# Where the cosine products and the score masks are computed, and how the shifts travel: one change to an eight-core attention and feed-forward kernel

## The diff under test

In the layers, the cosine product goes from VectorE to GpSimd, where it stands in the slot of the unit itself, behind the division. The mask matmul goes; VectorE adds the mask while it moves the scores from PSUM to SBUF (take_score), and the maxima and the subtraction read SBUF. In the first attention, the tiles of 128 queries of a group are cut from the four heads laid end to end, so that a group's shifts are one contiguous row, sent in one transfer in place of five; a tile that crosses a border between heads is computed in pieces. Parts that only declare buffers and semaphores are left out.

```diff
@@ -107,7 +107,8 @@
 GROUP = 4
 NG = HA // GROUP
 LANE = P // GROUP
-MAXIMA = GROUP * FULL + 1
+MAXIMA = GROUP * W // P
+FIRST_ORDER = (0, 5, 9, 13, 1, 6, 10, 14, 2, 7, 11, 15, 3, 8, 12, 16, 4)
 DENS = HA * W // P
 CONSTS_A = 3 * P + KT + 1
@@ -117,6 +118,18 @@
 def head(g, i):
     return NG * i + g
+
+
+def tile_pieces(t):
+
+
+    pieces, row = [], 0
+    while row < P:
+        i, q = divmod(t * P + row, W)
+        rows = next(n for n in (P, P // 2, P // 4) if row % n == 0 and row + n <= P and q + n <= W)
+        pieces.append((i, q, row, rows))
+        row += rows
+    return pieces
 def raw_source(k, part, w_qk, w_v):
@@ -222,7 +235,7 @@
         scored, exped, masked, valued = sem("a_scored"), sem("a_exped"), sem("a_masked"), sem("a_valued")
         acc_taken = sem("a_acc_taken")
         NDMA_STACK = 16 * 2 * len(TERMS_Q)
-        NDMA_SHIFT = 16 * (GROUP + 1)
+        NDMA_SHIFT = 16
@@ -272,7 +285,8 @@
                         if terms[t] == part:
                             rows = stack[DA * t:DA * t + DA, :].rearrange("r (h n) -> r h n", h=HA)
                             src = part_scr[side, part, :, 0:n].rearrange("(h r) n -> r h n", r=DA)
-                            sp.dma_start(rows[:, heads, :], src[:, heads, :]).then_inc(stacks_in[which], 16)
+                            place = slice(which * GROUP, (which + 1) * GROUP) if side == 0 else heads
+                            sp.dma_start(rows[:, place, :], src[:, heads, :]).then_inc(stacks_in[which], 16)
             group_heads = lambda g: slice(g, HA, NG)
@@ -285,12 +299,9 @@
             for part in range(3):
                 part_to_stacks(part, 1, group_heads(1))
-            shift = qs[SHIFT_ROW:SHIFT_ROW + 1, :].rearrange("a (i g n) -> a g i n", g=NG, n=W)
             for g in range(NG):
                 sp.wait_ge(m_ready, g + 1)
-                for i in range(GROUP):
-                    sp.dma_start(shift[:, g, i, 0:FULL * P], negmt[FULL * i:FULL * (i + 1), :]).then_inc(m_in, 16)
-                sp.dma_start(shift[:, g, :, FULL * P:W], negmt[GROUP * FULL:MAXIMA, :]).then_inc(m_in, 16)
+                sp.dma_start(qs[SHIFT_ROW:SHIFT_ROW + 1, g * GROUP * W:(g + 1) * GROUP * W], negmt[:, :]).then_inc(m_in, 16)
                 if g == 0:
                     for later in range(2, NG):
                         for part in range(3):
@@ -366,7 +377,7 @@
                                         ALU.add).then_inc(rotated, 1)
             for t in range(MAXIMA):
                 dve.wait_ge(first_filled, t + 1)
-                at = t if t == MAXIMA - 1 else t % GROUP * FULL + t // GROUP
+                at = FIRST_ORDER[t]
                 ins = nc.vector.tensor_reduce(negm[:, at:at + 1], first_tile(t)[:, :], axis=AX.X, op=ALU.max, negate=True)
                 ins.then_inc(first_used if t < MAXIMA - 1 else negm_ready, 1)
             for n, (what, g, i) in enumerate(G_STEPS):
@@ -468,10 +479,10 @@
                     pe.wait_ge(g_used, n - 1)
                 if what == "max":
                     t, c = i // KC, i % KC
-                    for hd in range(GROUP) if t == MAXIMA - 1 else (t // FULL,):
+                    for hd, q, row, n_rows in tile_pieces(t):
+                        at = (g * GROUP + hd) * W + q
                         h = head(g, hd)
-                        rows, q0 = (slice(hd * OWN, (hd + 1) * OWN), FULL * P) if t == MAXIMA - 1 else (slice(0, P), t % FULL * P)
-                        last = nc.tensor.matmul(gbank(n)[rows, :], qs[0:SHIFT_ROW, h * W + q0:h * W + q0 + rows.stop - rows.start],
+                        last = nc.tensor.matmul(gbank(n)[row:row + n_rows, :], qs[0:SHIFT_ROW, at:at + n_rows],
                                                 ks[0:SHIFT_ROW, h * S + c * BANK:h * S + (c + 1) * BANK], start=True, stop=True,
                                                 skip_group_check=True)
                     last.then_inc(g_filled, 1)
@@ -489,10 +500,11 @@
                 elif in_last > 2:
                     pe.wait_ge(exped, n - 2)
                 h = head(g, hd)
+                at = (g * GROUP + hd) * W
                 dst = score_tile(n)
                 for c in range(C):
                     last = nc.tensor.matmul(dst[:, c * BANK:c * BANK + CHA], ks[:, h * S + kt * P:h * S + (kt + 1) * P],
-                                            qs[:, h * W + c * CHA:h * W + (c + 1) * CHA], start=True, stop=True)
+                                            qs[:, at + c * CHA:at + (c + 1) * CHA], start=True, stop=True)
                 last.then_inc(scored, 1)
             def pieces(kt):
@@ -537,10 +549,9 @@
                     pe.wait_ge(v_ready, 1)
                 if t >= GROUP:
                     pe.wait_ge(first_used, t - GROUP + 1)
-                for i in range(GROUP) if t == MAXIMA - 1 else (t % GROUP,):
+                for i, q, row, n_rows in tile_pieces(FIRST_ORDER[t]):
                     of_head = slice(i * LANE, i * LANE + DA)
-                    rows, q0 = (slice(i * OWN, (i + 1) * OWN), FULL * P) if t == MAXIMA - 1 else (slice(0, P), t // GROUP * P)
-                    last = nc.tensor.matmul(first_tile(t)[rows, c * BANK:(c + 1) * BANK], rest[of_head, 0, q0:q0 + rows.stop - rows.start],
+                    last = nc.tensor.matmul(first_tile(t)[row:row + n_rows, c * BANK:(c + 1) * BANK], rest[of_head, 0, q:q + n_rows],
                                             rest[of_head, 1, c * BANK:(c + 1) * BANK], start=True, stop=True, skip_group_check=True)
                 if c == KC - 1:
                     last.then_inc(first_filled, 1)
...
@@ -875,6 +886,16 @@
             pool.wait_ge(*first_over)
             nc.gpsimd.memset(prob[:, :, :], 0.0).then_inc(pool_init, 1)
+            def cosine_product(u):
+                lo, hi = tokens(chunk(u))
+                n = hi - lo
+                pool.wait_ge(raw_ready, 2 * u + 2)
+                pool.wait_ge(table_in, 16)
+                if u >= 2:
+                    pool.wait_ge(qk_ready, u - 1)
+                nc.gpsimd.tensor_tensor(rot[:, u % 2, :, 0:n], raw[:, u % 2, :, 0:n], table[:, 0:4:2, lo:hi],
+                                        ALU.mult).then_inc(cos_done, 1)
+
             def add_rotated(u):
                 n = TN[chunk(u)]
                 pool.wait_ge(cos_done, u + 1)
@@ -893,6 +914,8 @@
                     split_low(pool, k)
                 if soft is not None:
                     divide(soft)
+                if new is not None:
+                    cosine_product(new)
                 if s in A_NORMALISE:
                     g = A_NORMALISE.index(s)
                     pool.wait_ge(inv_in, 16 * (g + 1))
@@ -945,27 +968,23 @@
             for c in range(C):
                 split_high_tokens(c)
                 split_low_tokens(c)
-            nc.vector.tensor_copy(identb[:, :], ident)
             for r, special in ((0, special0), (1, special1)):
                 ins = nc.vector.tensor_copy(mask[:, r, 0:SPECIAL, :],
                                             in_reach.rearrange("p (o n) -> p o n", o=1).broadcast_to([P, SPECIAL, KB]))
                 nc.vector.tensor_copy(mask[:, r, SPECIAL, :], special)
                 ins = nc.vector.tensor_copy(mask[:, r, SPECIAL + 1:STRIP, :],
                                             in_reach.rearrange("p (o n) -> p o n", o=1).broadcast_to([P, STRIP - SPECIAL - 1, KB]))
-            ins.then_inc(dve_init, 1)
-
-            def rotate(u, which):
+            ins.then_inc(mask_ready, 1)
+            dve.wait_ge(mask_ready, 1)
+            dve.wait_ge(*first_over)
+            nc.vector.memset(pscore[:, :], 0.0).then_inc(score_cleared, 1)
+
+            def sine_product(u):
                 lo, hi = tokens(chunk(u))
                 n = hi - lo
-                if which == 0:
-                    dve.wait_ge(raw_ready, 2 * u + 2)
-                    if u >= 2:
-                        dve.wait_ge(qk_ready, u - 1)
-                else:
-                    dve.wait_ge(swapped[u % 2], 32 * (u // 2 + 1))
-                src, dst, done = ((raw, rot, cos_done), (swp, swp, sin_done))[which]
-                nc.vector.tensor_tensor(dst[:, u % 2, :, 0:n], src[:, u % 2, :, 0:n], table[:, which:4:2, lo:hi],
-                                        ALU.mult).then_inc(done, 1)
+                dve.wait_ge(swapped[u % 2], 32 * (u // 2 + 1))
+                nc.vector.tensor_tensor(swp[:, u % 2, :, 0:n], swp[:, u % 2, :, 0:n], table[:, 1:4:2, lo:hi],
+                                        ALU.mult).then_inc(sin_done, 1)
             def normalise(u):
                 lo, hi = tokens(chunk(u))
@@ -978,18 +997,26 @@
                 nc.vector.scalar_tensor_tensor(qkn[:, q:k + 1:k - q, lo:hi], rinv[:, u % 2, :, 0:n], 1e12, rot[:, u % 2, :, 0:n],
                                                ALU.min, ALU.mult).then_inc(qk_ready, 1)
-            def column_maxima(u):
-
-                some = slice(0, COLUMNS[chunk(u)])
+            def take_score(u):
+
```

(65 more changed lines are left out.)

## What the kernel has to compute

```python
def _L0_attn_ref(x, w_q, w_k, w_v, w_o):          # 16 heads of 8
    q, k = rope(x @ w_q.T), rope(x @ w_k.T)
    coefs = softmax(einsum('bqhd,bkhd->bhqk', q, k) / sqrt(8))
    coefs = where(causal, coefs, 0.0)             # masked after the softmax
    return (coefs @ v) @ w_o.T

def local_attention(q, k, v):                     # windows of 32, looks one window back
    mask = (it < jb) | (it > jb + w) | (jb == -1)
    sim = einsum('bhwie,bhwje->bhwij', bq, bk2) * 8.0
    attn = softmax(where(mask, -finfo.max, sim))

def attn_layer(x, Wqkv, qs, ksc, Wo):             # 16 heads of 64
    q, k = l2norm(q) * qs, l2norm(k) * ksc
    q = q * cos * scale + rotate_half(q) * sin * scale
    k = k * cos / scale + rotate_half(k) * sin / scale
    return local_attention(q, k, v) @ Wo

for i in range(6):
    x = attn_layer(shift_tokens(x), ...) + x
    x = ffn_layer(shift_tokens(x), ...) + x       # gated, with gelu
```

## The kernel as it stood

| what | value |
|---|---|
| time before | 829.54 us (826.83 to 839.14) |
| profiled execution: its own time | 833.43 us |
| profiled execution: span of the slowest core | 831.9 us |
| spans of the 8 cores | 819.6 to 831.9 us |
| mean granted TensorE clock of the cores | 0.941 to 0.953 |
| busy share PE / DVE / ACT / POOL | 88% / 70% / 68% / 45% |
| chain of waits by engine: PE, issue, DVE, ACT, DMA, POOL, SPq | 68%, 7%, 7%, 6%, 5%, 4%, 3% |
| POOL busy / PE busy in the stretch 240 to 400 us | 82.32 / 149.21 us of 160 |

### Profiler output for the unedited kernel

The page is one execution under the profiler, slowest core; times in us unless marked ns, Lnnn a source line. Parts: engine busy times, 40 slices in busy tenths (PEclk is TensorE's granted clock), DMA queues, the critical chain, the costliest instruction groups (busy, mean ns, idle before and its releaser), DMA issues.

```text
span 831.9 us, 30514 instructions; the slowest of 8 cores (819.6 to 831.9 us)
## 1 busy us (share of the span) xinstructions
PE 731.2 (88%) x10528; PEld 457.1 (55%) x10528; DVE 583.0 (70%) x975; ACT 567.1 (68%) x1149; POOL 371.2 (45%) x333
## 2 busy tenths in 40 slices
PE   4779898888998998989989999899989987899974
PEld 3424333345565665756656666666656665566652
DVE  4657667507987887778878877668777785567732
ACT  3304565787788787887878868688687785568723
POOL 9503123253575544555436445364453544334430
PEclk9657999999999999999999999899999998799986
DMA  3237100017565464655546546365454754335410
GB/s 101 67 65 193 56 2 2 13 30 219 173 189 153 135 186 136 189 155 132 173 130 189 156 124 171 104 188 158 130 154 113 211 138 124 93 83 168 132 34 14
DMA packets 90653, 103.64 MB, mean 125 GB/s; under 512 B 10884, under 2 KB 80516, under 8 KB 90244
## 3 DMA queue, kind: packets, MB, share of 16 engines
q1 hardware_dynamic: 90504, 101.69, 43.9%
HBM read 24.06 MB, written 1.55 MB: 31 GB/s over the span
## 4 chain that ended last, share of the span: by engine, by line
PE 68%; issue 7%; DVE 7%; ACT 6%; DMA 5%; POOL 4%; SPq 3%; DVEq 0%; ACTq 0%; POOLq 0%
PE pqk L1265 10%; PE pattn L1344 7%; PE pscore L1316 7%; PE py L1355 7%; PE pqk L1295 6%; PE a_pacc L529 4%; DMA rinv<-rinvc 4%; PE pattn L1329 3%; PE a_pG L474 3%; PE a_pS L494 3%; PE pqk L1363 2%; PE px L1363 2%; PE px L1400 2%; DVE a_halfmax L379 2%; PE px L1379 2%
## 5 line engine op out<-in xcount | busy, mean ns | idle before, releaser
L886 POOL TENSOR_TENSOR prob<-prob,rec 128x320 f32<-128x320 f32 (+2 forms) x96 | 103.2, 1074 | 296.5 <-DVE rec L1003 296.5
L882 POOL TENSOR_TENSOR rot<-rot,swp 128x640 f32<-128x640 f32 (+5 forms) x96 | 145.8, 1519 | 17.6 <-DVE swp L967 17.6
L967 DVE TENSOR_TENSOR rot<-raw,table 128x640 f32<-128x640 f32 (+5 forms) x96 | 104.4, 1087 | 26.1 <-ACT raw L1141 26.1
L442 ACT ACTIVATE a_work<-a_pS 128x544 f32<-128x544 f32 x118 | 67.6, 624 | 66.7 <-PE a_pS L494 66.6
L978 DVE SCALAR_TENSOR_TENSOR qkn<-rinv,rot 128x640 f32<-128x640 f32 (+5 forms) x96 | 86.3, 899 | 31.2 <-DMA rinv<-rinvc 28.5
L1149 ACT ACTIVATE lnss<-pqk,epsc 128x320 f32<-128x320 f32 (+5 forms) x96 | 50.1, 522 | 82.1 <-PE pqk L1295 81.3
L985 DVE TENSOR_REDUCE negm<-pscore 128x5 f32<-128x320 f32 (+2 forms) x96 | 46.0, 479 | 66.6 <-PE pscore L1316 65.8
L1265 PE MATMUL pqk<-x_high,wqk_high 128*128 128x320 f32 (+5 forms) x192 | 78.7, 410 | 14.7 <-DVE x_low L919 11.8
L379 DVE TENSOR_REDUCE a_halfmax<-a_pG 128x1 f32<-128x512 f32 x102 | 68.3, 690 | 27.1 <-PE a_pG L474 26.5
L967 DVE TENSOR_TENSOR swp<-swp,table 128x640 f32<-128x640 f32 (+5 forms) x96 | 79.0, 823 | 8.0 <-DMA swp<-raw 7.5
L1355 PE MATMUL py<-ot,wo 128*128 128x320 f32 (+4 forms) x192 | 78.6, 493 | 1.6 <-ACT ot L1175 1.6
(11 more groups left out here) (159 smaller groups left out, 1607.4 us busy)
## 6 DMA issues: line engine op xcount, KB each, us to landing
swp<-raw SPq DMA_DIRECT2D x112, 160.0 KB, 2.3
rinv<-rinvc SPq DMA_DIRECT2D x112, 160.0 KB, 2.9
vb<-va SPq DMA_DIRECT2D x52, 192.0 KB, 2.9
raw_w<-in_w_qk SPq DMA_DIRECT2D x48, 128.0 KB, 2.5
vb<-va SPq DMA_DIRECT2D x32, 128.0 KB, 2.4
raw_w<-in_w_v SPq DMA_DIRECT2D x24, 128.0 KB, 2.4
wo<-in_w_oB SPq DMA_DIRECT2D x24, 128.0 KB, 2.9
swp<-raw SPq DMA_DIRECT2D x16, 192.0 KB, 2.9
```

The lines of the kernel that those rows point to most:

```text
L442: nc.scalar.activation(prob[:, n % NPROB, :].rearrange("p (c n) -> p c n", c=C), chunks(score_tile(n)), ACT.Exp, scale=SCALE_A).then_inc(e ...
L882: nc.gpsimd.tensor_tensor(rot[:, u % 2, :, 0:n], rot[:, u % 2, :, 0:n], swp[:, u % 2, :, 0:n], ALU.add).then_inc(rotated, 1)
L886: nc.gpsimd.tensor_tensor(prob_view(u), prob_view(u), by_column(rec, u), ALU.mult).then_inc(prob_ready, 1)
L967: nc.vector.tensor_tensor(dst[:, u % 2, :, 0:n], src[:, u % 2, :, 0:n], table[:, which:4:2, lo:hi], ALU.mult).then_inc(done, 1)
```

## A guess before measuring

The prediction took TensorE to set the pace in the layers. It summed 829.5 - 14 (mask matmul) + 3 (slots that don't fit, first units) - 2 (transfers) + 2 (extra pieces) to about 818 us, range 804 to 835.

## Measured

New time over old: 1.121, so slower.

| | before | after |
|---|---|---|
| time, median | 829.54 us, with the runs made beside the change 834.34 | 928.43 us (924.09 to 932.81) |
| ratio, 95% interval | | 1.121 (1.108 to 1.134) |
| profiled execution: own time, span of the slowest core | 833.43, 831.9 us | 932.69, 931.2 us |
| first attention's end (start of its last copy), by core | 183.0 to 184.1 us | 198.0 to 199.6 us on six cores, 208.7 and 208.9 on two |
| POOL busy / PE busy, 240 to 400 us | 82.32 / 149.21 us | 107.22 / 138.25 us |

What follows compares the result with a forecast made beforehand.

Steps and rivals of the forecast that it cites:

- the strongest way to the slower side: Layers: GpSimd misses the normalisation by 0.3 us in most units, scores wait, time near 838 us; no chance of its own given.
- TensorE for the pace of the layers: Layers: TensorE sets the pace, carrying 68% of the chain of waits.
- this just fits: Layers, GpSimd: reciprocal to rotated pair takes about 4.3 us; reciprocal done at 500.2, normalisation started at 504.71 in the slot shown.
- 3 us charged for the slots where it doesn't: Layers: 3 us added for slots where GpSimd's work doesn't fit, and for first units' cosine products awaiting the first attention's end.
- GpSimd, slowed by VectorE beside it: Layers: GpSimd misses the normalisation by 0.3 us in most units; the time ends near 838 us.
- the 1.08 us of the forecast: Layers: time VectorE loses when the cosine product leaves it, 1.08 us.
- 14 us off the time for 96 matmuls of 0.21 us: Layers, TensorE: dropping the mask matmul saves 20 us in all, of which 14 us counted.
- The price of the added addition: Layers, VectorE: adding scores and mask costs about as much as the addition on line 992, 0.49 us.
- The 2 us saved by the single transfer: First attention: four transfers of about 0.58 us issue time go, saving 2 us once, exposed.
- the extra matmul pieces at head borders: First attention: extra pieces cost 2 us, eating the saving from the transfers.
- That VectorE becomes less loaded: Layers: VectorE loses the cosine product, 1.08 us, and gains one addition, 0.49 us, so its load falls.

## Review

### Why the prediction was wrong

The forecast was 818 us, with 838 us as the strongest way to the slower side; the kernel takes 928 us, 12% more than before. The reasoning took TensorE for the pace of the layers, and that was true only of the kernel before: TensorE's share of the chain of waits fell from 68% to 40%.

**The main cause: the cosine product on GpSimd, about three fifths of the loss.** With it alone the kernel took 896.1 us, 8.0% more; the three parts of the change, each alone, cost 8.0, 2.8 and 2.6%, 13.4% in sum. It costs in two ways: about half is its position, and what is left is put down to the mutual exclusion of VectorE and GpSimd.

- *Its position.* The forecast counted division, cosine product and addition as 4.3 us, from the reciprocal to the rotated pair, and compared that with one slot, in which 4.5 us were to be had: "this just fits", with 3 us charged for the slots where it doesn't. This step failed: with the product alone the kernel lost 65 us. The way back was left out: normalisation, denominators and reciprocals on VectorE stand between the rotated pair and the next division, in the fixed order of the engines. From rows of the kernel before alone, the loop is 0.95 (normalisation) + 0.48 (denominators) + 0.19 (reciprocals) + 1.10 (division) + 1.55 + 1.55, and with about 0.4 us of hand-overs (an estimate) 6.2 us, against 6.4 us for one unit then. With the cosine product alone one unit took 7.0 us. The sum leaves out that the loop now puts the normalisation beside GpSimd's splitting of weights: 24 of 48 normalisations of one form were held by it there and took 1.7 us, the other 24 took 0.8 us. A loop that just fits is a pace: each delay in it is paid, since nothing makes up for it. The chain of waits of the changed kernel goes round this loop in 6.3 to 7.2 us, and in the turn of 7.2 us the normalisation was held for 0.9 us by a GpSimd instruction. With the product put ahead of the division, where GpSimd was waiting, the kernel took 866.0 us: 30 of the 65 us came back with the position alone.
- *The exclusion.* A VectorE instruction with two tensors from SBUF and a GpSimd instruction (all of those here read SBUF) don't run at the same time; the later one stands still until the other is over. With the cosine product on GpSimd ahead of the division, 9 of 51 normalisations of one form had no GpSimd instruction beside them and took 0.81 to 0.83 us; the other 42 took 1.89 us in the median. The forecast named "GpSimd, slowed by VectorE beside it" as a risk of 0.3 us for each unit; it did not see that the hold works both ways and lasts for a whole instruction. The run that shows it adds to the kernel before one GpSimd product for 79 units, which nobody waits for and which GpSimd has time for: it takes 893.6 us, 6.1% more than the kernel before beside it, and the mean normalisation goes from 0.90 to 1.47 us. The Trainium skill (SBUF — State Buffer, "SBUF: two separate sides") says that VectorE with two SBUF inputs and a GpSimd instruction that reads SBUF take turns on a shared pair of ports, held for the whole instruction. The traces agree: in that run a normalisation of 0.81 us took 2.17 us and ended 0.68 us after GpSimd's product, and so did, within 0.01 us, all 29 that started while GpSimd ran.

So the work went from the fuller engine to the emptier, but stayed in a resource that both use. Counted in that resource, the cosine product is 0.81 us on VectorE (the 1.08 us of the forecast is a mean with such holds in it) and 1.55 us on GpSimd: the move adds 0.7 us for each unit instead of taking anything away.

**The mask matmul: its saving wasn't there.** The forecast took 14 us off the time for 96 matmuls of 0.21 us. With the mask part alone the kernel took 849.9 us, 2.8% more. TensorE got its 0.2 us for each unit, but it is no longer the pace: it waited 21 us for the normalisation ahead of the scores (14 us ahead of the mask matmul before), and ScalarE's exponentials waited 25 us for the subtraction (4 us before). The price of the added addition was right (0.48 us against 0.49). What was missed is that the subtraction, whose input moved from PSUM to SBUF, now has two SBUF inputs and falls under the exclusion: 0.80 us on average, while those with no GpSimd instruction beside them still took 0.48 or 0.49 us. With the mask added in place in PSUM, so that the subtraction reads PSUM again, the ratio fell from 1.028 to 1.011.

**The first attention: 2 us charged for "the extra matmul pieces at head borders".** With this part alone the kernel took 851.1 us, 2.6% more, and its first attention ended about 15 us later. The 2 us saved by the single transfer were forecast well (2.2 us measured). The charge for the pieces had no row behind it; by their number they are few more, 44 matmuls instead of 40 for the first group. But in the kernel before these matmuls, of 8 rows each, ran side by side on different rows of the array, where neighbours in the order came from different heads. The tiles across the borders have two or three pieces of only two heads, and the last one took 0.63 us for each record where it had been 0.23, at the same granted clock of 0.50. The first shifts came 14.1 us later. The Trainium skill (TensorE: Matmul & The Clock Gate, Part 3) says that the weights of a small matmul are loaded during a running one only if they go to another row group, and that tiles placed so overlap. The two traces agree: 0.23 us for each record with four heads in turn, 0.63 us with two. Which of order, shared rows and shared columns costs most was not tried.

**That VectorE becomes less loaded** was wrong as well: it was busy for 597.3 us after and 583.0 before, though by the forecast's own prices 0.59 us for each unit went. Standing still for the other engine counts as busy: the subtractions, with unchanged work, rose from 45.7 to 90.7 us and the normalisations from 86.3 to 99.6 us.

What stays open: on two cores of the changed kernel's profiled execution the first attention ended another 9 to 11 us later, with a granted clock of 0.81 between 80 and 180 us on both (0.98 on another core). Two cores showed the same with the cosine product alone, and two with the mask added in place in PSUM. Those runs have the first attention of the kernel before, so it is not the new pieces; what sets it off was not found. It is a small part of the loss: in each of the changed kernel's four executions the slowest core was one of the two with the lowest mean clock, 1 to 11 us behind the slowest of the other six.

### What to carry to other kernels

Before work goes to an engine with idle time, ask what it waits for in that idle time: write down the closed loop of dependences through the fixed order of every engine, all the way back to its start, and compare its sum with the time for one unit. Between VectorE and GpSimd count one more resource: the sum of GpSimd's instructions that read SBUF and VectorE's instructions with two SBUF inputs; moving work between the two takes nothing from it, reading one operand from PSUM does. And before tiles of small matmuls are cut anew, look at which of them overlapped, for the cost is in the lost overlap and not in the number.

### What the runs showed of the hardware

The hold between VectorE and GpSimd lasts for whole instructions and goes both ways: a VectorE instruction of 0.81 us stood in the records with 2.17 us, and GpSimd's product with 2.13 us where its kind takes 1.55. What is left to do after the other engine's end is the same each time: 0.68 or 0.69 us for 29 of 29 held normalisations, 1.39 to 1.43 us for 29 of 29 held products. It is not only instructions with two inputs from SBUF that hold: three products that started during VectorE's cast of the tokens (one input, from SBUF) ended 1.39 us after it. VectorE's reductions (0.47 us) and its instructions with one input in PSUM (0.49 us) ran beside GpSimd at their usual length. A mean that lies well above the minimum of the same form (normalisation of 128x640 with the product ahead of the division: minimum 0.81 us, mean 1.55 us) is how such holds look in a table of groups. The kernel before had them already: GpSimd's division of 128x320 took 0.72 us in 9 cases and 0.89 us or more in the 54 that started during a VectorE instruction with two inputs from SBUF, 1.10 us in the mean.
